# A graph layer's edge stream: loops over blocks written out, and one comparison for each pair of a block in place of one for eight

### What does this kernel compute?

```
xn = layernorm(x)
feats = einsum('nf,hfo->hno', xn, W)                  # 4 heads of 64
z = s_self[:, src] + s_neigh[:, dst]
e = where(z > 0, z, 0.2 * z) * edge_weight
alpha = softmax of e over the edges that share a src node, per head
gnn = relu(segment_sum(alpha * feats[dst], src) + bias)
mix = linear attention over all nodes: q @ (normed k^T normed v) / n, then w_out, b_out
x = x + gnn + mix
x = x + mixture of 16 experts (top 2 per node) of layernorm(x), normed, gamma, beta
```

### What was edited?

The blocks are no longer looped: `blocks` writes all 26 out, for every engine that uses it. The comparison is made for one pair at a time. Twelve pairs (`AHEAD`) are compared before block 0, and behind each addition of pair s the comparison of pair s + 12 is issued, which may belong to the next block. The four comparisons of 8 pairs go. TensorE waits for the comparison of each pair instead of for that of each group. The wait ahead of a comparison, which guarded the reuse of its room, goes as well.

```diff
+    AHEAD = 2 * GP - RING
...
-    def blocks(eng, step, tally=None, links=0):
...
-        written(0, 1, "dots")
-        loop(1, DOTS // RB - 1, "dots", links + 13)
-        written(DOTS // RB - 1, DOTS // RB, "dots")
-        written(DOTS // RB, MIX // RB, "between")
-        loop(MIX // RB, LAST // RB, "mix", links)
-        written(LAST // RB, TURNS, "mix")
+    def blocks(step):
+
+        for k in range(NSB):
+            step(k, k % RB, k // RB, "dots" if k < DOTS - 1 else "between" if k < MIX else "mix")
...
             def add_up(k, b, s):
                 n = k * SB + s
-                if s % GP == 0:
-                    pe.wait_ge(hot_made, k * (SB // GP) + (s // GP + 1))
+                pe.wait_ge(hot_made, n + 1)
                 pe.wait_ge(scaled, n + 1)
...
-            def select(k, g):
-
-                wait_turn(dve, summed, k * SB + (g - 1) * GP + RING, RING + 1)
-                nc.vector.tensor_tensor(onehot[:, g % 2, :, :], lane_p.unsqueeze(1).to_broadcast([P, GP, P]),
-                                        pair_rel[:, ds(k * SB + g * GP, GP)].unsqueeze(2).to_broadcast([P, GP, P]),
+            def select(k, s):
+
+                at = s % (2 * GP)
+                nc.vector.tensor_tensor(onehot[:, at // GP, at % GP, :], lane_p, pair_rel[:, ds(k * SB + s, 1)].to_broadcast([P, P]),
                                         ALU.is_equal).then_inc(hot_made, 1)
...
                         mixing(k, b, stage, s)
                         add(k, tile, (s,))
+                        if more or s + AHEAD < SB:
+                            select(k, s + AHEAD)
...
-                adds(range(3, 8))
-                select(k, 2)
-                adds(range(8, 10))
+                adds(range(3, 10))
...
-                adds(range(14, 16))
-                select(k, 3)
-                adds(range(16, 18))
+                adds(range(14, 18))
...
                 adds(range(23, 25))
-                if more:
-                    select(k + 1, 0)
...
                 adds(range(28, SB))
-                if more:
-                    select(k + 1, 1)
...
-            select(0, 0)
             carries(0)
             arguments(0)
-            select(0, 1)
+            for s in range(AHEAD):
+                select(0, s)
```

More of the change, by code:

```diff
@@ L917, in step @@
                 mix_tables(k, b, stage)
-            blocks(sp, step)
+            blocks(step)
         @block.gpsimd
@@ L1016, in _ @@
             exponents(0, 0)
-            blocks(act, step)
+            blocks(step)
         @block.tensor
@@ L1195, in _ @@
             first(1)
-            blocks(pe, step)
+            blocks(step)
         @block.vector
@@ L1501, in _ @@
             dve.wait_ge(pair_copied, 4)
-            blocks(dve, step, fin, 10)
+            blocks(step)
             dve.wait_ge(added, NSB * SB + RING)
```

### What does the profiler show before the change?

How to read it: one execution, slowest core, us unless ns; L and a number is a source line. 1 busy time by engine, 2 the same in 40 slices (tenths; PEclk the granted TensorE clock), 3 DMA queues, 4 the chain that set the end, 5 groups by cost and what they waited for, 6 DMA issues and landing times. The chain is left out here.

```text
span 2429.7 us, 39676 instructions
## 1 busy us (share of the span) xinstructions
PE 1671.5 (69%) x7983; PEld 1242.3 (51%) x7984; DVE 1714.6 (71%) x3924; ACT 1394.7 (57%) x4628; POOL 1328.8 (55%) x1246
## 2 busy tenths in 40 slices
PE   3798941116577667677777777765540999999965
PEld 1354421113355455555545555533540999999854
DVE  6988899994588777888766676667970445444468
ACT  2555543323787887879796878696330444444344
POOL 2323310007777777777777777760674566666521
PEclk9999975557677777778788899888555999999988
DMA  6333310014555565464755555532567233333354
GB/s 202 129 131 131 143 74 0 0 71 132 142 171 185 159 196 165 150 193 138 217 145 176 145 169 149 156 102 83 144 83 101 92 105 106 104 106 105 98 173 151
DMA packets 167092, 317.35 MB, mean 131 GB/s; under 512 B 34339, under 2 KB 102480, under 8 KB 166942
## 3 DMA queue, kind: packets, MB, share of 16 engines
q1 hardware_dynamic: 104654, 166.68, 21.5%
q0 software_dynamic: 54176, 140.57, 20.5%
q10 hardware_dynamic: 8112, 8.55, 1.9%
HBM read 248.04 MB, written 67.65 MB: 130 GB/s over the span
## 5 line engine op out<-in xcount | busy, mean ns | idle before, releaser
L940 POOL DMA_INDIRECT big<-feat_d,pair_idx x832 | 820.6, 986 | 276.6 <-issue 189.9
L967 ACT ACTIVATE big<-big 128x64 f32<-128x64 f32 x3328 | 800.4, 334 | 0.8
L1066 PE MATMUL wide<-big 128*128 128x260 f32 x1664 | 603.8, 483 | 205.4 <-DVE big L1368 161.7
L1368 DVE TENSOR_TENSOR big<-big,wide 128x260 f32 x832 | 350.7, 422 | 208.2 <-PE wide L1066 94.2
L1066 PEld LDWEIGHTS wide<-big 128*128 128x128 f32 x1664 | 324.5, 228 | 305.1 <-ACT big L967 178.2
L297 ACT ACTIVATE big<-big 128x896 f32<-128x896 f32 (+2 forms) x153 | 136.9, 895 | 161.7 <-DVE big L521 147.7
L2063 PEld LDWEIGHTS p_h<-xT,w_sb 128*128 128x128 f32 x1808 | 221.4, 193 | 5.7
L2063 PE MATMUL p_h<-xT,w_sb 128*128 128x128 f32 x1808 | 221.8, 276 | 0.0
L2074 PE MATMUL p_o<-w_sb,hT 128*128 128x256 f32 x904 | 213.9, 379 | 1.1 <-DVE w_sb L2012 1.1
L269 POOL TENSOR_SCALAR xn<-X,mean,rstd 128x256 f32<-128x256 f32 x49 | 96.4, 1967 | 215.0 <-PE p_t L599 182.5
L1953 POOL DMA_INDIRECT moe_d<-x_out,x_to x113 | 134.3, 1189 | 135.2 <-DVE x_idx L1992 95.4
(11 more groups left out here) (327 smaller groups left out, 2784.4 us busy)
## 6 DMA issues: line engine op xcount, KB each, us to landing
big<-code_d SPq DMA_DIRECT2D x52, 512.0 KB
kv_d<-big SPq DMA_DIRECT2D x49, 512.0 KB, 2.7
X<-kv_d SPq DMA_DIRECT2D x12, 2048.0 KB, 11.7
big<-in_L_ffn_w_dram SPq DMA_DIRECT2D x32, 512.0 KB, 10.1
b_sb<-in_L_ffn_b_dram SPq DMA_DIRECT2D x113, 128.0 KB, 3.0
big<-feat_d,pair_idx POOLq DMA_INDIRECT x832
big<-moe_d SPq DMA_DIRECT2D x7, 1792.0 KB, 10.1
feat_d<-feat_sb SPq DMA_DIRECT2D x49, 130.0 KB, 2.7
```

The source lines that it names most:

```text
L940: nc.gpsimd.indirect_dma_start(out=rows[:, n // SB % RB, n % SB, :], out_offset=None, in_=m["feat_d"], in_offset=bass.IndirectOffsetOnAxis ...
L967: ins = nc.scalar.activation(rows[:, b, s, cols], rows[:, b, s, cols], ACT.Copy, scale=rows[:, b, s, HF + h:HF + h + 1])
L1066: nc.tensor.matmul(sums[s % RING][:, 0:HF + H], onehot[:, s // GP % 2, s % GP, :], rows[:, b, s, :], start=True, stop=True).then_inc(summe ...
L1368: nc.vector.tensor_tensor(of, of, sums[s % RING][:, 0:HF + H], ALU.add).then_inc(added, 1)
```

### How fast was the old version?

| | us |
|---|---|
| median of 3 runs | 2428.62 |
| lowest, highest | 2428.38, 2430.47 |
| the profiled execution's own time | 2431.5 |
| its span, from the first to the last instruction | 2429.7 |
| busy in the span: TensorE, VectorE | 1671.5, 1714.6 |
| busy in the span: ScalarE, GpSimd | 1394.7, 1328.8 |

### Faster or slower?

New time over old: 0.9946, so faster.

The changed kernel takes 2416.7 us (median of 20 runs, 2409.0 to 2426.8) against 2430.4 for the kernel before (20 runs, 2428.3 to 2433.5). The ratio is 0.9946, interval 0.9937 to 0.9955: faster by 0.54%, some 13 us. The forecast was faster, 2422.8 with a range of 2416 to 2431: the direction and the waits were right, the gain was forecast at less than half its size. The runs now lie 18 us apart, those of before 5.

A forecast was written before the change was run, and what follows sets the result against it. GpSimd's gathers were taken as the bound, VectorE as second. Removing GpSimd's 5.8 us of gaps, other terms entered at 0, took the 2428.6 us median to 2422.8; range 2416 to 2431.

The forecast's parts named there:

- GpSimd sets the pace, and only its waits can be gained: GpSimd's gathers bound the edge stream; of 1,079 us only 5.76 of waiting can be gained by freeing rows sooner.
- the four: Four pauses between GpSimd's gathers clearly longer than 0.30 us, with 5.76 us of excess in all.
- the tail behind the last gather: End of the stream, including ScalarE's 30.64 us of scaling; hangs on the last gather, change taken as 0.
- The stops where the loops jump back: VectorE's waits before the fade at five loop jumps, some 17 us; only GpSimd's gaps, within 5.76 us, could be gained.
- The comparisons, 0.7 us a dots block for VectorE: Four long comparisons leave, 3.7 us; 32 short ones cost 3.0; VectorE's dots block goes from 42.5 to 41.8 us.
- filled nearly without a hole: VectorE's dots block of 42.47 us, read as nearly fully occupied and so the second bound beside GpSimd's 42.1.
- Rival 1: All 32 short comparisons cost VectorE 0.20 us each; GpSimd waits 27 us, time about 2450; chance 0.09.
- what is open in this is the 32 us of stretching: Gathers' time above the median, partly from VectorE's scalings; no change entered, 6 us either way, range 2417 to 2429.
- rival 3: Scalings further apart let a gather through, 2.37 becoming 1.9 us in 12 blocks; 5.6 us more gain, 2417; chance 0.07.
- The larger code: Ten more written-out blocks; no instruction fetch stops expected in straight code, cost taken as nothing.
- TensorE's waits: 832 waits for comparisons instead of 104, met long before at twelve pairs ahead, some 15 us; cost taken as 0.
- a lead of some 10 us: Two buffered blocks of rows let GpSimd absorb about 10 us of VectorE's lag before waiting; an estimate.

The follow-up runs named there:

- 1: Kernel before with all 26 blocks written out, its four long comparisons a block kept: 2418.0 us, ratio 0.9942.
- 7: Kernel before with only the dots part's loop written out, mix loop and long comparisons kept: 2419.2 us, ratio 0.9964.
- 6: Changed kernel with scaling columns in PSUM and its one-pair comparisons issued in four bunches of 8 a block: 2430.1 us, ratio 1.0003 to the kernel before.
- 5: Kernel before with blocks written out and scaling columns in PSUM, long comparisons kept: 2410.5 us, ratio 0.9918.
- 3: Changed kernel with the 32 scaling columns in PSUM, so scalings have one SBUF operand: 2402.6 us, ratio 0.9880 to the kernel before.
- 4: Kernel before with only the 32 scaling columns moved to PSUM: 2424.3 us, ratio 0.9979.
- 8: Changed kernel with scaling columns in PSUM and comparisons 4 pairs ahead instead of 12: 2406.8 us, ratio 0.9915 to the kernel before.

### Why was the prediction right in direction and short in size?

*GpSimd sets the pace, and only its waits can be gained*: right as far as it went. All gaps are gone, 5.9 us, as forecast (a fifth one, of 0.40 at 956, goes with the four); the tail behind the last gather did not move.

*The stops where the loops jump back* made those gaps: that the loops made them is shown by 1 and, for the place, by 7. That it was their stops is shown only in part. What I did not count is that a written-out block is also shorter in itself: between jumps VectorE's looped dots block was 42.5 us, the written-out one of 1 is 41.9 on average, long comparisons and all. Over blocks 1 to 11 VectorE got 16.0 us shorter, and 10.1 of these were stops. No run takes the one away without the other.

*The comparisons, 0.7 us a dots block for VectorE*: the mechanism, that they lie in the additions' waits, is shown by 6, and by the additions that are no further apart. There was room, though the prediction called the block "filled nearly without a hole": in the block of the earlier trace rows VectorE is busy for 35.0 of 42.5 us, and some 5 of the rest are waits for an addition before or for TensorE's sum. The size was 0.3 us (5 against 3). In the time of the changed kernel it is nothing that can be told: 2416.7 with them, 2418.0 without. GpSimd has no gap in either, so what VectorE saves there only becomes waiting for gathers. Rival 1, that each costs its 0.20, is out; that is the price in bunches.

*The step that was mis-sized* is "what is open in this is the 32 us of stretching", entered at 0 with 6 either way. It moved by 4.7 us in the profiled run, and by 6.6 in the one of 1. The cause of the longest stretches, 18 of the 33 us, is shown by 3 and 4: the two SBUF operands of the scalings; where the other 14 or so come from was not looked into. Why it fell is not settled. All but two of the 13 longest gathers of the kernel before took 2.36 to 2.47 us; the changed kernel has ten above 1.5, six of 1.7 to 1.8 and four of 2.95, and in its blocks 10 to 12 the scalings lengthened a gather by no more than 0.4 us. So rival 3, in which the scalings, further apart, let a gather through at 1.9, came true in five blocks (1.82 across two scalings), and in four the opposite did (2.95 across three). But in 1 the scalings are 0.94 us apart as before, and the stretch fell as much; the distance alone is not the cause. That the moments at which they meet are a matter of luck fits the 18 us between runs, which shrink to 0.6 in 3; but the runs of 1, which has the scalings too, lie 1.4 us apart, and those of 4, 5 and 8, in which the scalings don't stretch, 8, 5 and 9. So the spread stays open as well. The rest of the difference between 5.9 and some 13 us, about 2 us, lies in front of the stream and in the steps. That the median still lies within the range is luck as much as judgement: the range allowed for the stretch either way, and the runs reach 7 us below it.

*The larger code* cost nothing that the profile shows. The 0.32 us before each fade is no new stop: from the last addition to the fade it is 0.95 us, and in 1, with the long comparison between, 1.48.

*TensorE's waits* for each comparison cost next to nothing at 12 ahead, as taken: in the changed kernel 0.7 us of its products' idle time ended with a comparison.

### What carries over to other kernels?

Find the engine that never rests first, and price every other engine's saving by how far it falls behind that one: here the same comparisons were worth nothing that can be told in one kernel and 8 us in the next, most likely since a lead of some 10 us, by estimate, hides lag until it is used up. Small instructions cost little where they fill a wait that the engine has anyway, and their full price in a bunch. When a DMA-issuing engine sets the pace, look at what stretches its instructions: moving 32 columns from SBUF to PSUM gave 14 us on top of the change, about as much as the change itself. In the kernel before, where VectorE was close behind, it gave some 6.

### What did the runs show that was not expected?

A gather that takes 0.95 us of GpSimd can take 1.8 to 3.0 us while VectorE multiplies two SBUF operands; of the gathers that meet the scalings of a block, one does in most blocks. It takes 0.95 when one of the operands lies in PSUM, with the multiplication itself at 0.67 us in both. The Trainium skill ("GPSIMD Engine Reference", section "1. Specifications") names contention with VectorE's instructions that have two SBUF inputs; the runs agree, and give the size. A stop at a loop's jump back seemed to grow with the comparisons by pairs, from 3.2 to 3.6 us to 3.9 to 4.5; counted from the last addition it is 4.5 to 5.2 us against 4.7 to 5.1. The idle time in front of an instruction is not what a stop costs when the instruction ahead of it has changed.
